# A Mamba layer with a gated mixture of experts: a new unrolled program in place of three looped stages

## The diff under test

The program is written anew, with no loops but the warm-up. The first 512 tokens' convolution is done on TensorE, with four shifted products whose weights have the taps folded in; the other tokens' channels are projected during the scan, six products of 512 columns. Gates and read keys are made in groups of 512 columns in set-up. The log decays are split into three bfloat16 pieces, and each chunk's matrix of differences is one product of 15 rows and one with a mask, both bfloat16. The scan's outputs have channels on the partitions, so its result needs no transposing. Three tiles run after scan step 1, the others between the products of steps 2 to 12. Tile outputs are scattered to the tokens' rows; after the last scatter the mixture's output is read in four pieces, gated and added.

```diff
 # TensorE
-            def log_decays(n, b, wait=True):
-                mm(bank[b][:], c("after"), L[:, bass.ds(n * NH, NH), :], start=True, stop=True).then_inc(seg_ps, 1)
+            def log_decays(n):
...
+                mm(bank[n % 2][:], seg_l[:, n * P:(n + 1) * P], seg_r[:, n * NH * P:(n + 1) * NH * P],
+                   start=True, stop=False)
+                mm(bank[n % 2][:], ident_bf[:], never[:].rearrange("p h t -> p (h t)"), start=False, stop=True).then_inc(seg_ps, 1)
+            def first_convolution(h):
+                pe.wait_ge(wxk_done, h + 1)
+                for k in range(K):
+                    ins = mm(bank[6 + h][:], wxk[:, h, k, :], xqT[:, k:k + GP], start=(k == 0), stop=(k == K - 1))
+                ins.then_inc(conv_ps, 1)
+            def back(j):
+                e = pe.value_load(te[0:1, j:j + 1], min_val=0, max_val=E - 1)
+                pe.wait_ge(h_done, j + 1)
+                if j >= 1:
+                    pe.wait_ge(f_done, j)
...
-                mm(bank[4][:, DI:2 * DI], vT[:, b, :], state[:, b, :], start=True, stop=True)
+                    for q in range(2):
+                        mm(bank[6][:, DI + q * P:DI + (q + 1) * P], state[:, n % 2, q * P:(q + 1) * P],
+                           vT[:, n * P:(n + 1) * P], start=True, stop=True)
...
+            def conv_inputs(g, h):
+                mm(bank[7][:], w_s[:, WX + h * P:WX + (h + 1) * P], tokens_T(g * GP, GP), start=True, stop=True)\
+                    .then_inc(x_ps, 1)
+            def step(n):
+                js = list(range(FIRST_TILE[n], FIRST_TILE[n] + TILES[n]))
+                if js:
+                    hide(js[0] + 1)
+                chunk_output(n)
+                if js:
+                    back(js[0])
+                if n + 2 < NT:
+                    transpose_inputs(n + 2)
+                if n + 1 < NT - 1:
+                    chunk_state(n + 1)
+                if js and js[0] + 2 < NJ:
+                    transpose_in(js[0] + 2)
+                if len(js) > 1:
+                    hide(js[1] + 1)
+                if n + 2 < NT:
+                    scores(n + 2)
+                if len(js) > 1:
+                    back(js[1])
+                if n >= 1:
+                    project_out(n - 1)
+                if len(js) > 1 and js[1] + 2 < NJ:
+                    transpose_in(js[1] + 2)
+                if n in XP_AT:
+                    pe.wait_ge(s_done, n)
+                    conv_inputs(*XP_AT[n])
 # constants
+BURST, BURST_AT = 3, 2
+TILES = [0, 0, 2, 2, 2, 2, 2, 2, 2, 2, 2, 1, 1, 0, 0, 0]
+XP_AT = {2: (2, 0), 3: (2, 1), 6: (3, 0), 7: (3, 1)}
 # ScalarE
+            def output_tile(j):
+                act.wait_ge(f_ps, j + 1)
+                if j >= 4:
+                    act.wait_ge(scattered[j % 4], 16 * (j // 4))
+                a(f_t[:, j % 4, :], bank[3][:, P:P + D], ACT.Copy).then_inc(f_done, 1)
 # GpSimd
+            def scatter(j):
+                pool.wait_ge(f_done, j + 1)
+                g.indirect_dma_start(f_rows, bass.IndirectOffsetOnAxis(tok_out[:, j:j + 1], 0), f_t[:, j % 4, :], None)\
+                    .then_inc(scattered[j % 4], 16)
+            def step(n):
+                js = list(range(FIRST_TILE[n], FIRST_TILE[n] + TILES[n]))
+                if n + 1 < NT - 1:
+                    decayed_state(n + 1)
+                if js and js[0] + 4 < NJ:
+                    gather(js[0] + 4)
+                add_outputs(n)
+                if js:
+                    scatter(js[0])
+                for j in js[1:]:
+                    if j + 4 < NJ:
+                        gather(j + 4)
+                    scatter(j)
 # VectorE
+            def step(n):
+                outputs(n)
+                if n + 2 < NT:
+                    inputs(n + 2)
+                    decayed_scores(n + 2)
+                gated(n)
+                if n + 2 < NT:
+                    next_state(n + 2)
+                if n >= 1:
+                    with_tokens(n - 1)
+                if n - 1 in XP_AT:
+                    conv_taps(*XP_AT[n - 1])
+                if n - 2 in XP_AT:
+                    conv_out(*XP_AT[n - 2])
 # SyncE, at the end
+            for k in range(4):
+                sp.wait_ge(scattered[k], 16 * ((NJ - k + 3) // 4))
+            f_tiles = f_rows[0:T, :].rearrange("(t p) d -> p t d", p=P)
+            for g in range(NG):
+                sp.dma_start(f_all[:, group(g), :], f_tiles[:, group(g), :]).then_inc(f_in[g], 16)
```

More of the change, by code:

```diff
@@ L58 @@
 CCOLS = _n
-S_DT, S_CUM, S_SUF, S_TOT, SCOLS = 0, 4, 8, 12, 16
+CFIRST = _AT["steps"][0]
+BURST, BURST_AT = 3, 2
+TILES = [0, 0, 2, 2, 2, 2, 2, 2, 2, 2, 2, 1, 1, 0, 0, 0]
+FIRST_TILE = [BURST + sum(TILES[:n]) for n in range(NT)]
+XP_AT = {2: (2, 0), 3: (2, 1), 6: (3, 0), 7: (3, 1)}
+HALO = 4
+R12 = 3 * NH
 def mamba_moe(nc, x, w_in, w_out, w1, w2, consts, out):
@@ L196, in mamba_moe, with chunk @@
+        f_in = [sem(f"f_in{g}") for g in range(NG)]
+        x_in = [sem(f"x_in{g}") for g in range(NG)]
+        out_done = [sem(f"out_done{i}") for i in range(NG + 1)]
+        gate_done, u_done, out_stored = sem("gate_done"), sem("u_done"), sem("out_stored")
         x_tiles = x[0].rearrange("(t p) d -> p t d", p=P)
-        out_rows = out[0]
+        out_tiles = out[0].rearrange("(t p) d -> p t d", p=P)
         def bc(ap, shape):
             return ap.to_broadcast(shape)
+        def chunk(t3, n):
+            return t3[:, :, n * P:(n + 1) * P]
@@ L206, in _ @@
         def _(sp):
[L207 to L211, removed]
+            for g in range(2):
+                sp.dma_start(xs[:, group(g), :], x_tiles[:, group(g), :]).then_inc(load_x[g], 16)
+            sp.dma_start(cst[:, 0:CFIRST], consts[:, 0:CFIRST]).then_inc(load_first, 16)
@@ L238, in _ @@
[L238 to L241, removed]
-            with sp.Fori(0, (NJ - 3) // 4 - 1) as i:
-                for k in range(4):
-                    sp.wait_ge(h_ps, 4 * i + k + 1)
-                    load_w1(4 * i + k + 4, k)
-                    store_f(4 * i + k, k)
-            last = NJ - 7
-            for j in range(last, NJ):
-                if j + 4 < NJ:
-                    sp.wait_ge(h_ps, j + 1)
-                    load_w1(j + 4, j % 4)
-                store_f(j, j % 4)
@@ L273, in _ @@
-            for n in range(AHEAD):
-                step(n, n % 2, n // 2)
-            with sp.Fori(AHEAD // 2, NT // 2 - 2) as i:
-                step(2 * i, 0, i)
-                step(2 * i + 1, 1, i)
-            for n in range(NT - 4, NT + 1):
-                step(n, n % 2, n // 2)
-            store_out(NT - 1, 1)
-            for b in range(2):
-                sp.wait_ge(out_stored[b], 16 * NT // 2)
+            sp.dma_start(w2_s[:], w2).then_inc(load_w2, 16)
+            sp.wait_ge(pieces_done, 3)
@@ new lines, in _ @@
+            sp.wait_ge(ecT_done, 1)
+            sp.dma_start(ec_rows, ecT[:]).then_inc(ec_stored, 16)
+            sp.wait_ge(te_done, 1)
+            for j in range(4):
+                load_w1(j)
+            sp.wait_ge(ec_stored, 16)
+            for g in range(NG):
+                for half in range(2):
+                    rows = ec_rows.rearrange("(g n q b) t -> b g q n t", g=NG, q=2, b=2)[half, g]
+                    for q in range(2):
+                        sp.dma_start(ecum[half * HD:(half + 1) * HD, q, g * GP:(g + 1) * GP].rearrange("p (n t) -> p n t", t=P),
+                                     bc(rows[q].unsqueeze(0), [HD, GT, P])).then_inc(ecum_in[g], 16)
@@ new lines, in _ @@
+            for g in range(NG - 1):
+                sp.wait_ge(out_done[g], 1)
+                sp.dma_start(out_tiles[:, group(g), :], xn[:, group(g), :]).then_inc(out_stored, 16)
+            last = (NG - 1) * GT
+            sp.wait_ge(out_done[NG - 1], 1)
+            sp.dma_start(out_tiles[:, last:NT - 1, :], xn[:, last:NT - 1, :]).then_inc(out_stored, 16)
+            sp.wait_ge(out_done[NG], 1)
+            sp.dma_start(out_tiles[:, NT - 1, :], xn[:, NT - 1, :]).then_inc(out_stored, 16)
@@ L295, in _ @@
                     mm(bank[7][:], zeros[:, 0:P], zeros[:], start=True, stop=True)
-            pe.wait_ge(load_cst, 16)
+            pe.wait_ge(ident_ready, 2)
+            pe.wait_ge(load_w, 16)
+            for h in range(2):
+                ins = tr(bank[3][:, h * P:(h + 1) * P], w_s[:, WX + h * P:WX + (h + 1) * P], ident[:])
+            ins.then_inc(wT_ps, 1)
             def transpose_group(g):
@@ new lines, in read_keys @@
+            def read_keys(g):
+                pe.wait_ge(w_bc_done, 1)
+                if g < 2:
+                    pe.wait_ge(cv0_done, g + 1)
+                else:
+                    pe.wait_ge(v_done, g - 1)
+                mm(bank[6 + g % 2][:], w_bc[:], tokens_T(g * GP, GP), start=True, stop=True).then_inc(v_ps, 1)
+            gates(0, 0)
+            gates(0, 1)
+            pe.wait_ge(sums_ready, 3)
+            pe.wait_ge(log_decay_done, 1)
+            pe.wait_ge(wT_done, 2)
```

(232 more changed lines are left out.)

1024 lines of the change are left out of this document (425 added, 599 removed).

## The computation

```python
xn = layernorm(x)
# s: 4 heads of 64, state 128
z, x_ssm, B, C, dt_raw = split(rmsnorm(xn) * norm_w @ in_proj_w.T)
xc = silu(causal_conv(x_ssm, conv_w, taps=4) + conv_b)
dt = softplus(dt_raw + dt_bias);  dA = exp(-exp(A_log) * dt)
h = h * dA_t + (dt_t * xc_t) B_t;  y_t = h C_t + D * xc_t      # over the tokens
s = xn + (y * silu(z)) @ out_proj_w.T
# f: the one expert e of 8 with the largest logit
e = argmax(xn @ Wg + bg)
f = gelu(xn @ W1[e]) @ W2[e]                                     # hidden size 512
```

## Baseline

| | before |
|---|---|
| median of 3 runs | 176.72 us (175.13 to 177.88) |
| profiled execution's span | 175.3 us, 3,944 instructions |
| TensorE busy | 153.4 us (88%) |
| VectorE busy | 124.4 us (71%) |
| ScalarE busy | 66.5 us (38%) |
| GpSimd busy | 106.7 us (61%) |
| chain that ended last | TensorE 40%, VectorE 34%, issue 11%, transfers 5% |
| moved | 19.28 MB, mean 110 GB/s |

### Profiler output for the unedited kernel

One profiled execution on the slowest core, in us unless ns is written; L12 is line 12 of the kernel. 1 busy time (PEld: TensorE's weight loads), 2 busy tenths in 40 slices (PEclk: granted clock), 3 DMA queues, 4 the chain that ended last, 5 costly groups with the idle time before them and its releaser, 6 DMA issues.

```text
span 175.3 us, 3944 instructions
## 1 busy us (share of the span) xinstructions
PE 153.4 (88%) x953; PEld 121.1 (69%) x954; DVE 124.4 (71%) x324; ACT 66.5 (38%) x159; POOL 106.7 (61%) x138
## 2 busy tenths in 40 slices
PE   6924899999299989899999989799999999999860
PEld 2311895343233589789999989679999989998640
DVE  1899607599891113586778762589999999999950
ACT  2061212565025652222222316644455535453220
POOL 4089000099072699975556100689999999999911
PEclk9985555899759999999999999999999999999996
DMA  5990620006240136765777851110123233322321
GB/s 157 342 411 0 191 78 2 0 0 174 69 123 31 15 105 153 196 189 146 209 198 175 163 162 36 32 30 17 51 89 94 77 94 108 104 78 77 105 90 30
DMA packets 18825, 19.28 MB, mean 110 GB/s; under 512 B 2192, under 2 KB 14864, under 8 KB 18688
## 3 DMA queue, kind: packets, MB, share of 16 engines
q1 hardware_dynamic: 17568, 16.62, 31.2%
q0 software_dynamic: 1248, 2.56, 7.1%
HBM read 12.70 MB, written 3.60 MB: 93 GB/s over the span
## 4 chain that ended last, share of the span: by engine, by line
PE 40%; DVE 34%; issue 11%; DMA 5%; ACT 3%; DVEq 2%; SPq 1%; POOLq 0%; ACTq 0%
PE bank L390 9%; PE bank L400 9%; PE bank L358 7%; DVE y L1096 6%; DVE late L833 5%; PE bank L310 4%; DVE y L1092 3%; DVE sg_c L1068 3%; PE bank L318 3%; DMA w_t<-w 3%; DMA late<-x 2%; DVE y L1089 2%; DVE cv L962 2%; PE bank L481 1%; PE bank L303 1%
## 5 line engine op out<-in xcount | busy, mean ns | idle before, releaser
L708 POOL DMA_INDIRECT xg<-xn_rows,tok_i x23 | 25.0, 1089 | 19.0 <-PE bank L382 12.2
L587 ACT ACTIVATE hT<-bank 128x512 f32<-128x512 f32 x23 | 13.6, 597 | 32.0 <-PE bank L390 31.9
L400 PE MATMUL bank<-w_s,hT 128*128 x184 | 25.3, 281 | 0.5 <-ACT hT L587 0.4
L390 PE MATMUL bank<-xgT,w_t 128*128 128x128 f32 x184 | 24.8, 278 | 0.6 <-DMA w_t<-w 0.6
L390 PEld LDWEIGHTS bank<-xgT,w_t 128*128 128x128 f32 x184 | 22.4, 191 | 1.6 <-DMA w_t<-w 0.8
L400 PEld LDWEIGHTS bank<-w_s,hT 128*128 128x128 f32 x184 | 22.3, 191 | 1.6 <-issue 1.1
L987 DVE COPY f_t<-bank 128x128 f32<-128x128 f32 x23 | 6.7, 291 | 19.4 <-PE bank L400 19.4
L699 POOL TENSOR_SCALAR_AFFINE_SELECT L<-decay 128x1024 f32<-128x1024 f32 x8 | 9.0, 1157 | 17.2 <-DVE decay L929 17.2
L358 PE MATMUL bank<-L,cst 128*128 128x512 f32 (+1 forms) x32 | 18.1, 695 | 0.1
L481 PEld LDWEIGHTS bank<-x_dt,m 128*128 128x128 f32 x128 | 16.8, 192 | 0.8
L481 PE MATMUL bank<-x_dt,m 128*128 128x64 f32 x128 | 16.0, 268 | 0.0
(11 more groups left out here) (155 smaller groups left out, 349.6 us busy)
## 6 DMA issues: line engine op xcount, KB each, us to landing
w_t<-w SPq DMA_DIRECT2D x23, 256.0 KB, 3.3
w_s<-w SPq DMA_DIRECT2D x1, 2048.0 KB, 10.1
late_c<-late SPq DMA_DIRECT2D x15, 128.5 KB, 2.0
f_rows<-f_t SPq DMA_DIRECT2D x23, 64.0 KB, 2.7
late<-x SPq DMA_DIRECT2D x4, 256.0 KB, 3.6
xn_rows<-xn SPq DMA_DIRECT2D x1, 1024.0 KB, 5.2
out<-o_c SPq DMA_DIRECT2D x16, 64.0 KB, 1.6
early_c<-early SPq DMA_DIRECT2D x12, 72.0 KB
```

Of the source, the lines that this page charges most:

```text
L390: ins = mm(bank[k % 2][:, h * P:(h + 1) * P], w1_t[:, k, h * P:(h + 1) * P], xgT[:, k, :], start=True, stop=True)
L400: ins = mm(bank[6 + k % 2][:, 0:D], hT[:, k % 2, h, :], w2_s[:, bass.ds(e * (HC * D) + h * D, D)], start=(h == 0), stop=(h == HC - 1))
L587: a(hT[:, k, :, :], bank[k][:].rearrange("p (h t) -> p h t", h=HC), ACT.Gelu_apprx_tanh).then_inc(h_done, 1)
L708: g.indirect_dma_start(xg[:, j % 4, :], None, xn_rows, bass.IndirectOffsetOnAxis(tok_i[:, j:j + 1], 0))\
```

## Timing with the edit

New time over old: 1.143, so slower.

The new program is slower: 203.06 us, median of four executions (200.12 to 207.23), against 176.69 us before. The ratio is 1.143, with a 95% interval of 1.133 to 1.153; ratios here leave disturbed executions out, so they are not quite the quotients of the medians. The profiled execution has a span of 200.5 us.

What follows compares the result with a forecast made beforehand. The prediction took TensorE's work to bound the merged scan and mixture: 57 us of set-up, 94 us of TensorE work and 10 us of tail and hand-offs made 161 us, range 149 to 174 us.

Steps and rivals of the forecast that it cites:

- 94 us of TensorE work: After set-up: scan steps 43 us, 23 tiles 46 us and six projections 5 us on TensorE, in place of 115 us.
- Hand-offs between the queues 5 us: Whole kernel: allowance of 5 us for hand-offs between the queues, added to set-up, TensorE's work and the tail.
- TensorE's own work has to shrink; it does shrink: Scan and mixture: gates, read keys and result transposes leave the scan step, which falls from about 3.6 to 2.7 us.
- half the price: Set-up: sixteen decay products of about 0.86 us each become bfloat16, at perhaps half the price; keys and gates fill part.
- 0.86 us each with waits: Set-up before the change: 6.00 us for eight decay records, two a product, read as about 0.86 us a product.
- a stall of TensorE on a weight load: Before the change: a 4.91 us stall that would go, weights being wanted every 3.5 us, not every 2 us.
- Set-up ends at 57 us: Set-up: about 60 us before, put at 57 us with cheaper decays, their gain partly filled by keys and gates.
- The tail of 5 us: End of the kernel: the last chunk and the final store take some 5 us.
- strongest rival: Scan and mixture: in-order queues make steps and tiles add to 115 us, 183 us in all; slower overall given 0.07.
- GpSimd: Two-tile steps: its four indirect transfers of 1.09 us each stay below TensorE's 6.7 us, so they do not limit.
- the 6.7 us that the sum gave TensorE: Scan step with two tiles: TensorE's work of 6.7 us stays the limit against VectorE and GpSimd.

## Afterwards

### Why the prediction was wrong

The prediction was 161 us, faster, from a sum of 57 us of set-up, 94 us of TensorE work, 5 us of hand-offs and 5 us of tail. Measured were 203.06 us, slower by 14.3% (interval of the ratio 1.133 to 1.153).

**Main cause.** The new program puts each tile's transpose right in front of the product that uses it, with ScalarE's copy between them and, in the steps, four scalings ahead of that copy. TensorE, whose queue runs in order, was idle for 14.4 of the 81.4 us of the steps with tiles, 14.1 us of it ahead of that product. With only the order of TensorE and ScalarE changed inside those steps, the idle time there fell to 2.6 us and the kernel took 189.49 us, 13.6 us less, which is half of the 26.4 us lost. A second cause is the wait of 4.1 us in set-up for fifteen small transfers. With the read-key products moved into that wait alone the kernel took 197.14 us, 5.9 us less. Both together gave 184.22 us, so they add, and account for 18.8 of the 26.4 us. With the start of the tiles reordered as well and the last gatings drawn into the scan it was 177.24 us, the time before within 2%; what each of these two gave is not separated by times, and the start of the tiles is not shown to have given anything apart from a higher clock.

**"Hand-offs between the queues 5 us."** This is the step that failed most: behind set-up the prediction added up TensorE's work and allowed 5 us for all its waits. From 91.2 us to the last product TensorE's work was sized well: 82.3 us busy (66.96 and 15.29), where 20 tiles at 2.0 us, 14 steps at 2.7 us and four projections at 0.86 us make 81.2 us. But its idle time there was 17.0 us, and 23.7 us with the steps 0 and 1 and the first three tiles. The prediction took the engine with the most work for the limit, and never followed one tile through the new order: transpose, copy on another engine, product.

**"TensorE's own work has to shrink; it does shrink."** It did not: 156.2 us busy against 153.4. The gates, keys and transposes that left the steps (about 0.87 us a step, 14 us) came back in set-up: eight gate products and four key products of 512 columns at 0.86 us (10.3 us; 13.6 us as they ran, since three of the four keys took 1.7 to 2.0 us at the lower clock), and beside them stand six projections (5 us) and eight small products that fold the taps into the weights (2.05 us in the chain). The bfloat16 decays were not at half the price: two products a chunk, 0.32 us each at the full clock and 0.54 us at the lower one, so 0.64 to 1.08 us against the 0.86 us that the float32 form was put at; all sixteen took 18.1 us before and 14.6 us after, by the sums of their records. The sum counted the removals from the steps at full size, and let the additions vanish in set-up's idle time.

**Two readings of the rows before.** The prediction read 6.00 us for four float32 decay products as 0.86 us each with waits, and 4.91 us as a stall of TensorE on a weight load that would go. The windows and the list of waits of the kernel before show neither:

```profile
47.80:53.80 6.00, 6.00 (x9) 2.11 (x8) 5.28 (x10) 1.79 (x3) 4.30 (x4) 0.59 0.36 101
...
PE bank L390 <- DMA w_t<-w: 0.6, 1, 0.6
```

TensorE was busy for all of the 6.00 us, at a mean clock of 0.59, so a product cost 1.5 us there. The 4.91 us are the length of the transfer; TensorE was idle for 0.6 us ahead of the product that needed it. The stall stood in no term of the sum.

**"Set-up ends at 57 us."** The scan's first product came at 59.0 us, but half of the decays still lay behind it. Steps 0 and 1 and three tiles then took from 59.5 to 91.2 us, 31.7 us, where the sum had 13 us for them (two steps at 2.7 us, two projections, three tiles at 2.0 us). Eight decays at 0.64 us are 5 us of the difference; the rest is idle time (19.5 less 16.5, and 12.2 less 8.6 us) and products at the lower clock, which was 0.50 to 0.62 of the full one from 70.0 to 77.5 us and 0.57 to 0.75 from 82.5 to 87.5 us.

**The tail of 5 us** was 10.0 us: the mixture's output is read once the last tile is scattered, and VectorE's gatings stood behind the whole scan. They were the smaller part of it: with three of them drawn in between the last steps, and the tiles ended a step earlier, the end came 12.8 us after the last scan output product in place of 14.0 us.

**The other side.** The prediction's strongest rival, steps and tiles that simply add up, at 183 us, named the right kind of cause and the wrong form. Interleaving as such is no loss in the new program: with all tiles in one go it took 224.51 us, 21 us more; a tile by itself then took 3.24 us, where it had been 1.90 us before the change, and scan steps by themselves took up to 8.5 us. **GpSimd** was rightly judged: its four indirect transfers of about 1.0 us in a step didn't limit, and with TensorE's and ScalarE's order changed two-tile steps fell from 9.0 to 7.1 us with the same transfers in them, near the 6.7 us that the sum gave TensorE.

### What to carry to other kernels

When two chains are merged into one in-order queue, follow one item through the new order: count, for each product, what stands between it and the copy on another engine that it needs, and what stands ahead of that copy in the other engine's queue. A sum of busy times on the fullest engine is only a lower bound until each such gap has work in it. When work moves from a loop to set-up, write down both columns, and give the arrival its full price.

### What the runs showed of the hardware that was not expected

The same program's time goes with TensorE's granted clock: with the tiles' order, the read keys and the start of the tiles changed, four executions took 175.01, 181.15, 181.83 and 186.79 us at mean granted clocks of 0.940, 0.896, 0.900 and 0.872. Idle time isn't all that lowers the clock. With the read-key products moved into the wait for the small transfers, TensorE was busy without a break from 41.4 us on. The clock was 0.98 from 45.4 to 48.9 us, and then 0.51 from 48.9 to 51.0 us. What lowered it there stays open.

Small transfers cost the queue that sends them time: in the changed kernel twelve of 4 KB and three of 16 KB took SyncE about 0.6 us each to send out, 9.4 us in all, longer than the median of 1.7 us that one of the 4 KB transfers needed to land.
